# Splitting index transfers and respacing side work in a gated cross-attention kernel with table-decoded FFN weights

## The chip, the core and the metric

The kernel runs on one core of one Trainium2 chip. Its engines are TensorE (PE in the profile; PEld is its weight load), VectorE (DVE), ScalarE (ACT), GpSimd (POOL) and SyncE (SP), which only issues DMAs. The metric is the device time of one execution in microseconds (us).

## The reference

1024 tokens (4 x 256) of width C = 256; the context has 1024 rows as well.

```python
# attention: 16 heads of 16; q, k, v and the probabilities are rounded to 8-bit grids
q = fq(scale * (layernorm(x) @ Wq + bq)); k, v = fq(ctx @ Wkv + bkv)
attn = fq_unsigned(softmax(q @ k.T))
x = x + tanh(g_xattn) * ((attn @ v) @ Wp + bp)
# FFN: its three matrices are given as indices into a table of 16 values
Wg, Wu = lut[gate_idx], lut[up_idx]      # 688 x 256 each
Wd = lut[down_idx]                       # 256 x 688
y = layernorm(x)
x = x + tanh(g_ffn) * ((silu(y @ Wg.T) * (y @ Wu.T)) @ Wd.T)
```

## The kernel before

**Units.** After a prologue (keys, values, the first queries) the kernel is a loop over 128 units: NT = 8 token tiles of 128 rows times H = 16 heads, unit u = 16 t + h. Each unit is one head's scores for 128 tokens against 1024 keys. TensorE makes them in a PSUM bank of 128x1024 (L1000), VectorE takes the row's extreme (L812, `max_unit`), ScalarE the exponential into a pair buffer (L627, `exp_unit`), SyncE transposes a pair of units by DMA (L333, `transpose_probs`), and TensorE multiplies by V (L1026, `times_v`), six units later. Every engine runs its own list of instructions in order and waits on semaphores. Until unit 34 (`TRIPLE`) there are two score banks and three pair buffers: the exponential of unit u needs the landed transpose of pair u/2 - 3, and the scores of unit u the exponential of unit u - 2. From then on there are three banks and six buffers.

**Side work.** `beside(u)` on each engine does what is not attention: the decoding of the FFN weights in units 1 to 32; the projection of attention and the layernorm of tile t - 1 late in tile t; the FFN of tile t - 2 in tile t (gate and up products at heads `GU`, the down product at heads 14 and 15). The queries of tile n are projected in unit 2 (n = 1) or 16 (n - 2) + 12.

**Decoding.** The indices of a matrix (m = 0 gate, 1 up, 2 down) are cast to 16 bits by ScalarE (`indices_to_16_bits`), stored to DRAM (`keep_indices`, L346) and loaded back replicated over partitions (`spread_indices`, L356): 16 rows of 11008 columns become 128 partitions, in three DMAs a call. There are 30 pieces: 9 for each of the first two matrices (1280 columns, the last 768) and 12 for the third, of which the first six read columns 0 to 5504 and the last six read from 5504 on. For piece i VectorE compares the columns with two values (L803, `mark_places`, in unit i + 1), TensorE turns the marks into weights (L1089, unit i + 2), ScalarE copies them out (L636, unit i + 3), GpSimd adds three parts (L475, L477). The third matrix shares its `spread` buffer with the first.

**SyncE's list** sets the order of the transfers: spread call (0, 0), four key transposes, the transpose of the queries of tile 0, the indices of matrices 1 and 2, call (0, 1), two transposes of V, and then, unit by unit, the pair transposes with the calls of `SPREADS` between them. Call (m, c) is part c of matrix m: the first part has `HEAD_COLS` = 5120, 5120 and 5504 columns, the second the rest.

**Newton.** The second layernorm of a tile takes 1/sqrt from a bit guess on VectorE (`guess_rstd2`) and three Newton steps on GpSimd (`newton`), for the last tile on VectorE (`invert_std2`).

Of the kernel before, what the change touches and what calls it, by code (L numbers as in the profile page):

```python
# [6 lines left out]
def gated_cross_attention_and_lut_ffn(  # L7
# [23 lines left out]
    P = 128  # L31
# [31 lines left out]
    NP = len(PIECES)  # L63
    PARTS = PG * CC * IR
# [12 lines left out]
    with ExitStack() as ctx:  # L77
# [85 lines left out]
        var2 = sb("var2", [P, 1], fp32)  # L163
        bits2 = sb("bits2", [P, 1], i32)
        rs = [sb(f"rs{i}", [P, 1], fp32) for i in range(4)]
        nt1 = sb("nt1", [P, 1], fp32)
        nt2 = sb("nt2", [P, 1], fp32)
# [46 lines left out]
        in_spread = [[sem(f"in_spread{m}_{c}") for c in range(2)] for m in range(MATS)]  # L214
# [16 lines left out]
        def residual_slot(t):  # L231

            return 13 if t < NT - 1 else 12

# [47 lines left out]
        SPREADS = {3: (1, 0), 7: (1, 1), 11: (2, 0), 17: (2, 1)}  # L282
        HEAD_COLS = (4 * PG * C, 4 * PG * C, IC // 2)
# [14 lines left out]
        def _(sp):  # L298
# [50 lines left out]
            def spread_indices(m, c):  # L349
# [3 lines left out]
                cols = slice(0, HEAD_COLS[m]) if c == 0 else slice(HEAD_COLS[m], IC)  # L353
# [17 lines left out]
            for m in V_ORDER:  # L371
                transpose_v(m)
            for u in range(NU):
# [19 lines left out]
        def _(pool):  # L393
# [85 lines left out]
            def newton(p):  # L479
                pool.wait_ge(s["magic_ready"], p + 1)  # L480
                n = 9 * p
                for i in range(3):
                    a, b = rs[i], rs[i + 1]
                    if i:
                        pool.wait_ge(s["newton_step"], n + 3 * i)
                    pool.tensor_scalar(nt1[:, :], a[:, :], a[:, 0:1], var2[:, 0:1], ALU.mult, ALU.mult).then_inc(s["newton_step"], 1)  # L486
                    pool.wait_ge(s["newton_step"], n + 3 * i + 1)
                    pool.tensor_scalar(nt2[:, :], nt1[:, :], -0.5, 1.5, ALU.mult, ALU.add).then_inc(s["newton_step"], 1)
                    pool.wait_ge(s["newton_step"], n + 3 * i + 2)
                    pool.tensor_scalar(b[:, :], a[:, :], nt2[:, 0:1], 1.0, ALU.mult, ALU.mult).then_inc(s["newton_step"], 1)  # L490
                pool.wait_ge(s["newton_step"], n + 9)
# [15 lines left out]
            def beside(u):  # L507
# [3 lines left out]
                if h == XBIAS:  # L511
                    pool.tensor_tensor(x_sb[:, t, :], x_sb[:, t, :], bp_sb[:, :], ALU.add).then_inc(s["xbias_ready"], 1)
# [37 lines left out]
            pool.wait_ge(s["xn_ready"], NT)  # L550
# [6 lines left out]
        def _(act):  # L557
# [107 lines left out]
            def beside(u):  # L665
# [3 lines left out]
                if 1 <= u < X_GROUPS:  # L669
                    store_xnT(u)  # L670
                if u < X_GROUPS - 1:
                    if u == 0:
                        act.wait_ge(s["shift_ready"], 2)
# [546 lines left out]
```

## Time and profile before

| | |
|---|---|
| median of 3 runs | 301.27 us (300.85 to 302.54) |
| the profiled execution | 303.22 us, span 301.1 us, mean granted clock 0.846 |
| PE / DVE / ACT / POOL busy | 244.7 / 242.7 / 206.7 / 157.1 us |
| queue q1 (all of SyncE's DMAs but few) | 54.24 MB, 90.6% of 16 engines' span |

A row of the profile gives a start or a count, a duration, the engine, the line, and out<-in by tile names. A bracket behind a row is the time that the engine sat idle before it, with who ended it. For SyncE the duration is that of the issue: it is long when the queue doesn't take the descriptors. Rows of like instructions are merged with a count; a merged row can begin with the first and end with the last of them.

### The profile page before, as it was taken

The numbers are of one execution on the slowest core, as the hardware profiler recorded it, in microseconds if no ns is written. First come the engines' busy times: TensorE is split into PE (matmuls) and PEld (weight loads), VectorE is DVE, ScalarE is ACT, GpSimd is POOL, SyncE is SP. The second block draws the span as 40 slices with busy tenths as digits, with TensorE's granted clock in tenths as the row PEclk, the third lists the DMA queues.
The fourth block names the chain that finished last, engine by engine and source line by source line (L and its number), as shares of the span: only waits on it lengthen the run. The fifth ranks groups of instructions, "written<-read, shape, count | busy, mean of one in ns | idle before, by whom it ended". The sixth has DMA issues, their size and how long they took to land. (4 is left out here: it accounts for less than half of the span.)

```text
span 301.1 us, 7209 instructions
## 1 busy us (share of the span) xinstructions
PE 244.7 (81%) x2672; PEld 170.8 (57%) x2672; DVE 242.7 (81%) x496; ACT 206.7 (69%) x386; POOL 157.1 (52%) x308
## 2 busy tenths in 40 slices
PE   6998038666956739679999999899999999998976
PEld 5753015443634426447657667566756666676965
DVE  3598983999999959858899899799899899873342
ACT  0354059766766657767979979969988989965222
POOL 1458260586378423595367458438448533544320
PEclk9999555855565557659999999999999999999799
DMA  7659998999999999586999999999999999988001
GB/s 264 198 204 206 207 346 204 269 195 227 226 223 172 225 199 168 110 167 151 168 180 242 187 214 179 194 215 193 229 204 179 224 216 195 177 191 158 2 0 35
DMA packets 166550, 56.79 MB, mean 189 GB/s; under 512 B 161522, under 2 KB 164724, under 8 KB 165748
## 3 DMA queue, kind: packets, MB, share of 16 engines
q1 hardware_dynamic: 163936, 54.24, 90.6%
q10 hardware_dynamic: 2580, 2.10, 2.1%
q8 instruction: 21, 0.34, 0.5%
q14 instruction: 13, 0.11, 0.1%
HBM read 13.85 MB, written 2.11 MB: 53 GB/s over the span
## 5 line engine op out<-in xcount | busy, mean ns | idle before, releaser
L812 DVE TENSOR_SCALAR_CACHE_REDUCE ctxT_sb<-S 128x1024 f16<-128x1024 f32 x128 | 152.7, 1218 | 23.3 <-PE S L1000 23.0
L627 ACT ACTIVATE work<-S,ebias 128x1024 uint16<-128x1024 f32 x80 | 88.8, 1113 | 41.2 <-DVE ctxT_sb L812 34.4
L1000 PE MATMUL S<-keysT,qT 64*128 64x512 f16 x256 | 56.3, 439 | 29.5 <-ACT work L627 17.7
L627 ACT ACTIVATE spread<-S,ebias 128x1024 uint16<-128x1024 f32 x48 | 53.1, 1112 | 4.6 <-DVE ctxT_sb L812 4.0
L1000 PEld LDWEIGHTS S<-keysT,qT 64*128 64x128 f16 x256 | 12.4, 95 | 48.9 <-ACT work L627 23.4
L501 POOL TENSOR_TENSOR vT<-vT 128x256 f32<-128x256 f32 x21 | 15.3, 729 | 42.7 <-ACT vT L661 42.7
L803 DVE TENSOR_SCALAR marks<-spread,group_sb 128x1280 bf16<-128x1280 bf16 (+3 forms) x60 | 35.1, 626 | 2.9 <-PE S L1089 2.8
L475 POOL TENSOR_TENSOR parts<-parts 128x160 f32<-128x160 f32 (+3 forms) x30 | 15.5, 516 | 32.2 <-ACT parts L636 26.7
L1058 PE MATMUL B<-yT,wg 128*128 128x128 f32 x144 | 26.2, 307 | 2.5 <-issue 1.8
L1089 PE MATMUL S<-pickers,marks 128*128 128x48 bf16 (+1 forms) x536 | 24.0, 205 | 0.5 <-DVE marks L803 0.4
L1058 PEld LDWEIGHTS B<-yT,wg 128*128 128x128 f32 x144 | 19.6, 197 | 7.2 <-issue 3.6
L1089 PEld LDWEIGHTS S<-pickers,marks 128*128 128x128 bf16 (+1 forms) x536 | 21.3, 111 | 4.0 <-DVE marks L803 2.0
L1058 PE MATMUL B<-yT,wu 128*128 128x128 f32 x144 | 22.7, 281 | 0.0
L1026 PEld LDWEIGHTS A<-vint,spread 128*128 128x128 f16 x384 | 13.2, 96 | 12.2 <-issue 11.9
L1058 PEld LDWEIGHTS B<-yT,wu 128*128 128x128 f32 x144 | 19.8, 199 | 0.0
L1026 PE MATMUL A<-vint,spread 128*128 128x16 f16 x384 | 16.7, 170 | 3.0 <-ACT oT L643 2.3
L1070 PE MATMUL B<-wd,vT 128*128 128x256 f32 x72 | 18.5, 393 | 0.0
L486 POOL TENSOR_SCALAR nt<-rs,var 128x1 f32<-128x1 f32 x21 | 7.2, 343 | 19.3 <-DVE rs L839 17.8
L505 POOL TENSOR_TENSOR vT<-vT 128x256 f32<-128x256 f32 x21 | 15.3, 727 | 1.7
L627 ACT ACTIVATION_READ_ACCUMULATOR work<-S,ebias 128x1 f32 x80 | 15.8, 197 | 0.0
L636 ACT COPY parts<-S 128x480 f32<-128x480 f32 (+3 forms) x30 | 15.3, 508 | 0.0
L1026 PE MATMUL A<-vint,work 128*128 128x16 f16 x224 | 10.0, 172 | 6.5 <-ACT oT L643 5.0
(158 smaller groups left out, 452.3 us busy)
## 6 DMA issues: line engine op xcount, KB each, us to landing
spread<-idx_dram SPq DMA_DIRECT2D x2, 736.0 KB
spread<-idx_dram SPq DMA_DIRECT2D x4, 368.0 KB
spread<-idx_dram SPq DMA_DIRECT2D x2, 688.0 KB
spread<-idx_dram SPq DMA_DIRECT2D x4, 344.0 KB
spread<-idx_dram SPq DMA_DIRECT2D x2, 640.0 KB
spread<-idx_dram SPq DMA_DIRECT2D x4, 320.0 KB
idx_dram<-idx SPq DMA_DIRECT2D x3, 344.0 KB, 7.5
ctxT_sb<-ctxT SPq DMA_DIRECT2D x2, 512.0 KB, 3.9
```

Source lines behind the costliest of these rows:

```text
L475: pool.tensor_tensor(part(0), part(0), part(1), ALU.add).then_inc(s["sum_step"], 1)
L501: pool.tensor_tensor(gu[:, 1, :], gu[:, 0, :], gu[:, 1, :], ALU.mult).then_inc(s["gated_ready"], 1)
L505: pool.tensor_tensor(h, h, gu[:, 1, :], ALU.mult).then_inc(s["h_ready"], 1)
L627: nc.scalar.activation(probs[pair_buffer(p)][:, j, :], score_buffer(u)[:, :], ACT.Exp, bias=ebias[u % 3][:, :], scale=-1.0, accum_out=psum ...
L636: nc.scalar.copy(parts[i % 2][0:rows, :, 0:cols], decode_bank(i)[0:rows, 0:3 * PARTS].rearrange("p (e c) -> p e c", e=3)[:, :, 0:cols]).th ...
L803: last = nc.vector.tensor_scalar(target, source, group_sb[:, v:v + 1], None, ALU.is_equal)
L812: nc.vector.tensor_scalar(junk[:, u % 2, :], score_buffer(u)[:, :], math.log(PMAX), None, ALU.add, ALU.min, accum_out=ebias[u % 3][:, :]). ...
L1000: last = nc.tensor.matmul(score_buffer(u)[:, c * HALF:(c + 1) * HALF], qT[t % 2][c * R:(c + 1) * R, h, :], keysT[c * R:(c + 1) * R, h, :], ...
L1026: last = nc.tensor.matmul(O[:, h * D:(h + 1) * D], probsT[pair_buffer(p)][:, j, i, :].bitcast(fp16), vint[:, i, h * D:(h + 1) * D], start= ...
L1058: last = nc.tensor.matmul(bank[:, half + j * P:half + (j + 1) * P], w[:, k, c * P:(c + 1) * P], yT[:, k, :], start=(k == 0), stop=(k == CC ...
L1070: last = nc.tensor.matmul(down_bank(p), h[:, c * P:(c + 1) * P], wd[:, c, :], start=(c == 0), stop=(c == FCH - 1))
L1089: last = nc.tensor.matmul(target, hot[i % HOTS][v][:, first:first + rows], pickers[:, v, :, :], start=(v == 0), stop=(v == VP - 1))
```

## The change

Calls of `spread_indices` become smaller and more: three parts for matrix 0 (2560, 3840 and 4608 columns; the last is issued behind the V transposes, ahead of pair 0), four for matrix 1 (2560, 2560, 2560, 3328) and four for matrix 2 (2752 each). `mark_places` waits for all parts up to the end of its piece. Normalising x (`norm_x`), its transposes and copies (`X_UNITS`), and the two casts of indices (`TO_16_BITS`) move to other units. GpSimd no longer waits for all of x ahead of the loop, but in unit 6 of each tile for that tile. The first gate and up product waits for the weights of two matrices, the first down product for all. A Newton step has two operations with a factor -0.5 folded into `half2`.

```diff
+    CHUNKS = ((0, 2 * PG * C, 5 * PG * C, IC),
+              (0, 2 * PG * C, 4 * PG * C, 6 * PG * C, IC),
+              (0, IC // 4, IC // 2, 3 * IC // 4, IC))
+    SPREADS = {3: (1, 0), 5: (1, 1), 7: (1, 2), 9: (1, 3), 12: (2, 0), 15: (2, 1), 18: (2, 2), 21: (2, 3)}
+        X_UNITS = {1: 1, 6: 2, 10: 3, 14: 4}
+        TO_16_BITS = {0: 1, 2: 2}
-        SPREADS = {3: (1, 0), 7: (1, 1), 11: (2, 0), 17: (2, 1)}
-        HEAD_COLS = (4 * PG * C, 4 * PG * C, IC // 2)
...
# SyncE
-                cols = slice(0, HEAD_COLS[m]) if c == 0 else slice(HEAD_COLS[m], IC)
+                cols = slice(CHUNKS[m][c], CHUNKS[m][c + 1])
...
             for m in V_ORDER:
                 transpose_v(m)
+            spread_indices(0, 2)
...
# GpSimd: newton
-                    pool.tensor_scalar(nt1[:, :], a[:, :], a[:, 0:1], var2[:, 0:1], ALU.mult, ALU.mult).then_inc(s["newton_step"], 1)
...
-                    pool.tensor_scalar(nt2[:, :], nt1[:, :], -0.5, 1.5, ALU.mult, ALU.add).then_inc(s["newton_step"], 1)
...
-                    pool.tensor_scalar(b[:, :], a[:, :], nt2[:, 0:1], 1.0, ALU.mult, ALU.mult).then_inc(s["newton_step"], 1)
+                    pool.tensor_scalar(nt1[:, :], a[:, :], a[:, 0:1], half2[:, 0:1], ALU.mult, ALU.mult).then_inc(s["newton_step"], 1)
...
+                    pool.tensor_scalar(b[:, :], nt1[:, :], 1.5, a[:, 0:1], ALU.add, ALU.mult).then_inc(s["newton_step"], 1)
...
                 if h == XBIAS:
+                    pool.wait_ge(s["xn_ready"], t + 1)
...
-            pool.wait_ge(s["xn_ready"], NT)
...
# ScalarE
-                if 1 <= u < X_GROUPS:
-                    store_xnT(u)
-                if u < X_GROUPS - 1:
-                    if u == 0:
-                        act.wait_ge(s["shift_ready"], 2)
-                    norm_x(range(*x_group(u + 1)))
-                if u + 1 in (1, 2):
-                    indices_to_16_bits(u + 1)
+                if u in X_UNITS:
+                    store_xnT(X_UNITS[u])
+                if u + 1 in X_UNITS and u:
+                    norm_x(range(*x_group(X_UNITS[u + 1])))
+                if u in TO_16_BITS:
+                    indices_to_16_bits(TO_16_BITS[u])
...
+            act.wait_ge(s["shift_ready"], 2)
+            norm_x(range(*x_group(1)))
             for u in range(NU):
                 exp_unit(u)
                 beside(u)
...
# VectorE: mark_places, guess_rstd2 (invert_std2 is changed as newton is)
-                dve.wait_ge(in_spread[m][0], 16 * len(SPREAD_PARTS))
-                if at[1] * F >= HEAD_COLS[m] if m == 2 else (at + n) * C > HEAD_COLS[m]:
-                    dve.wait_ge(in_spread[m][1], 16 * len(SPREAD_PARTS))
+                end = (at + n) * C if m < 2 else (at[1] + n) * F
+                for c, first in enumerate(CHUNKS[m][:-1]):
+                    if first < end:
+                        dve.wait_ge(in_spread[m][c], 16 * len(SPREAD_PARTS))
...
+                    nc.vector.tensor_scalar(half2[:, :], mv2[:, 1:2], -0.5, -0.5 * EPS, ALU.mult, ALU.add).then_inc(s["ln_step"], 1)
...
# TensorE
-                if 1 <= u < X_GROUPS:
-                    if u > 1:
-                        pe.wait_ge(s["xnT_stored"], u)
-                    transpose_xn(u)
+                if u in X_UNITS:
+                    if X_UNITS[u] > 1:
+                        pe.wait_ge(s["xnT_stored"], X_UNITS[u])
+                    transpose_xn(X_UNITS[u])
...
                             if p == 0:
-                                pe.wait_ge(s["weights_stored"], NP)
+                                pe.wait_ge(s["weights_stored"], len([q for q in PIECES if q[0] < 2]))
...
                     if DOWN[h][0] == 0:
                         pe.wait_ge(s["x1_ready"], t)
+                        if t == 2:
+                            pe.wait_ge(s["weights_stored"], NP)
...
-                    pe.wait_ge(s["xnT_stored"], X_GROUPS if n > 1 else 2)
+                    pe.wait_ge(s["xnT_stored"], next(g for g in range(X_GROUPS) if n < x_group(g)[1]) + 1)
```

## Rows read from the trace of the kernel before

**Rows 1.** Two stretches: busy PE, PEld, DVE, ACT, POOL; granted clock, DMA share, GB/s.
```profile
38.80:126.10 87.30, 59.45 (x857) 38.17 (x858) 76.07 (x144) 58.61 (x110) 46.53 (x86) 0.60 1.06 215
60.00:100.00 40.00, 27.46 (x446) 17.91 (x447) 39.34 (x68) 26.10 (x50) 27.10 (x47) 0.56 1.11 214
```

**Rows 2.** Waits in 40 to 126 us: who waited for whom, total, times, longest.
```profile
ACT work L627 <- DMA work<-work: 6.7, 2, 4.1
```

**Rows 3.** Timeline of SyncE's issues, 17 to 60 us: start, duration, line, operation.
```profile
19.12 2.06 SPq L356 DMA_DIRECT2D spread<-idx_dram  x3
21.23 13.86 SPq L313 DMA_TRANSPOSE keysT<-work  x4
35.13 1.57 SPq L325 DMA_TRANSPOSE qT<-qparts  x1
...
40.39 8.53 SPq L318 DMA_TRANSPOSE vint<-vTint  x2
48.96 2.17 SPq L333 DMA_TRANSPOSE work<-work  x1
```

**Rows 4.** Timeline of SyncE's issues, 64 to 118 us.
```profile
67.25 2.05 SPq L356 DMA_DIRECT2D spread<-idx_dram  x3
69.41 6.65 SPq L333 DMA_TRANSPOSE ctxT_sb<-work  x1
...
82.88 6.36 SPq L333 DMA_TRANSPOSE work<-work  x1
...
98.19 6.21 SPq L333 DMA_TRANSPOSE work<-work  x1
...
109.91 2.49 SPq L333 DMA_TRANSPOSE zq_both<-work  x1
```

**Rows 5.** Timeline of VectorE, 38 to 61 us; idle time before a row in brackets.
```profile
38.63 0.15 DVE L904 TENSOR_SCALAR tg2h<-tg 128x1 f32<-128x1 f32 x1
39.67 1.23 DVE L812 TENSOR_SCALAR_CACHE_REDUCE ctxT_sb<-S 128x1024 f16<-128x1024 f32 x1 [0.89 <-PE S L1000]
...
46.16 1.22 DVE L812 TENSOR_SCALAR_CACHE_REDUCE ctxT_sb<-S 128x1024 f16<-128x1024 f32 x1 [0.77 <-PE S L1000]
...
49.06 1.02 DVE L803 TENSOR_SCALAR marks<-spread,group_sb 128x1280 bf16<-128x1280 bf16 x2 [1.67 <-PE S L1089]
52.17 1.23 DVE L812 TENSOR_SCALAR_CACHE_REDUCE ctxT_sb<-S 128x1024 f16<-128x1024 f32 x1 [2.08 <-PE S L1000]
...
58.42 1.22 DVE L812 TENSOR_SCALAR_CACHE_REDUCE ctxT_sb<-S 128x1024 f16<-128x1024 f32 x1
```

**Rows 6.** Timeline of ScalarE, 30 to 62 us.
```profile
43.03 1.32 ACT L572 CAST idx<-wu 128x1376 bf16<-128x1376 int32 x1
```

**Rows 7.** Timeline of TensorE, 30 to 62 us.
```profile
48.78 2.06 PE L964 MATMUL A<-wq_sb,xnT 128*128 128x256 f32 x4
```

**Rows 8.** Timeline of VectorE, 98 to 142 us.
```profile
106.44 0.87 DVE L803 TENSOR_SCALAR marks<-spread,group_sb 128x1024 bf16<-128x1024 bf16 x2
110.99 1.23 DVE L812 TENSOR_SCALAR_CACHE_REDUCE ctxT_sb<-S 128x1024 f16<-128x1024 f32 x1 [3.67 <-PE S L1000]
```

**Rows 9.** Timeline of GpSimd, 96 to 150 us.
```profile
125.15 0.19 POOL L488 TENSOR_SCALAR nt<-nt 128x1 f32<-128x1 f32 x1
...
131.73 0.45 POOL L477 TENSOR_TENSOR wd<-parts 48x128 f32<-48x128 f32 x1
```

**Rows 10.** Timeline of ScalarE, 98 to 142 us.
```profile
129.99 0.37 ACT L649 COPY yT<-A 128x256 f32<-128x256 f32 x1 [1.12 <-PE A L1032]
```

**Rows 11.** Timeline of TensorE, 104 to 142 us.
```profile
132.28 1.19 PE L1058 MATMUL B<-yT,wg 128*128 128x128 f32 x4 [1.79 <-issue]
```

**Rows 12.** Timeline of VectorE, 262 to 301 us.
```profile
285.50 0.27 DVE L848 TENSOR_SCALAR nt<-rs,var 128x1 f32<-128x1 f32 x1
285.81 0.15 DVE L849 TENSOR_SCALAR nt<-nt 128x1 f32<-128x1 f32 x1
286.00 0.21 DVE L850 TENSOR_SCALAR rs<-rs,nt 128x1 f32<-128x1 f32 x1
```

More of the change, by code:

```diff
@@ L163, in gated_cross_attention_and_lut_ffn @@
         var2 = sb("var2", [P, 1], fp32)
+        half2 = sb("half2", [P, 1], fp32)
         bits2 = sb("bits2", [P, 1], i32)
@@ L166, in gated_cross_attention_and_lut_ffn @@
         nt1 = sb("nt1", [P, 1], fp32)
-        nt2 = sb("nt2", [P, 1], fp32)
         yn = sb("yn", [P, C], fp32)
@@ L213, in gated_cross_attention_and_lut_ffn @@
         kept = [sem(f"kept{m}") for m in range(MATS)]
-        in_spread = [[sem(f"in_spread{m}_{c}") for c in range(2)] for m in range(MATS)]
+        in_spread = [[sem(f"in_spread{m}_{c}") for c in range(len(CHUNKS[m]) - 1)] for m in range(MATS)]
         idx_dram = nc.dram_tensor("idx_dram", [MATS, IR, IC], bf16, kind="Internal").ap()
@@ L480, in newton @@
                 pool.wait_ge(s["magic_ready"], p + 1)
-                n = 9 * p
+                n = 6 * p
                 for i in range(3):
@@ L828, in guess_rstd2 @@
             def guess_rstd2(p, step):
-                n = 4 * p
+                n = 5 * p
                 if step == 0:
@@ L836, in guess_rstd2 @@
                 else:
-                    chain(nc.vector.tensor_scalar(var2[:, :], mv2[:, 1:2], EPS, None, ALU.add), "ln_step", n + 3)
-                    chain(nc.vector.tensor_scalar(bits2[:, :], var2[:, :].bitcast(i32), 1, None, ALU.logical_shift_right), "ln_step", n + 4)
+                    nc.vector.tensor_scalar(var2[:, :], mv2[:, 1:2], EPS, None, ALU.add).then_inc(s["ln_step"], 1)
+                    nc.vector.tensor_scalar(half2[:, :], mv2[:, 1:2], -0.5, -0.5 * EPS, ALU.mult, ALU.add).then_inc(s["ln_step"], 1)
+                    dve.wait_ge(s["ln_step"], n + 3)
+                    chain(nc.vector.tensor_scalar(bits2[:, :], var2[:, :].bitcast(i32), 1, None, ALU.logical_shift_right), "ln_step", n + 5)
                     nc.vector.tensor_scalar(rs[0][:, :].bitcast(i32), bits2[:, :], -1.0, float(0x5F3759DF), ALU.mult,
@@ L844, in invert_std2 @@
                 dve.wait_ge(s["magic_ready"], p + 1)
-                n = 0
                 for i in range(3):
                     a, b = rs[i], rs[i + 1]
-                    chain(nc.vector.tensor_scalar(nt1[:, :], a[:, :], a[:, 0:1], var2[:, 0:1], ALU.mult, ALU.mult), "last_newton", n + 1)
-                    chain(nc.vector.tensor_scalar(nt2[:, :], nt1[:, :], -0.5, 1.5, ALU.mult, ALU.add), "last_newton", n + 2)
-                    chain(nc.vector.tensor_scalar(b[:, :], a[:, :], nt2[:, 0:1], None, ALU.mult), "last_newton", n + 3)
-                    n += 3
+                    chain(nc.vector.tensor_scalar(nt1[:, :], a[:, :], a[:, 0:1], half2[:, 0:1], ALU.mult, ALU.mult), "last_newton", 2 * i + 1)
+                    chain(nc.vector.tensor_scalar(b[:, :], nt1[:, :], 1.5, a[:, 0:1], ALU.add, ALU.mult), "last_newton", 2 * i + 2)
                 dve.wait_ge(s["yT_ready"], p)
```

7 lines of the change are left out of this document (3 added, 4 removed).

## The prediction

> **What bounds the kernel now.** I read the windows by stage first [rows 1]. Over the decoding units (38.8 to 126.1 us) VectorE is busy 76.1 of 87.3 us, and between 60 and 100 us 39.3 of 40: there it sets the pace, a maximum and two comparisons a unit. But the DMA share of the same stretches is 1.06 and 1.11. The timeline of SyncE's issues says what that means: from 40.4 us one issue follows on another almost without a gap until past 112 us, and the reader should look at the durations [rows 4]. A pair transpose with nothing large ahead of it takes 2.49 us to issue (109.91); right behind a spread call it takes 6.65, 6.36 or 6.21 us, because the queue doesn't take it. So two things run nearly full in this stretch, VectorE and the queue, and the change touches both.
>
> Next, where VectorE is not busy. It sits idle 0.89 us ahead of unit 0, 0.77 + 1.67 + 2.08 us in units 3 and 4 [rows 5], while ScalarE runs casts and normalisations and TensorE a query projection; then 3.67 us ahead of unit 26 [rows 8], because the exponential of unit 24 had waited 4.1 us for a landed transpose, the longest of two such waits, 6.7 us together [rows 2]. After that comes a place where TensorE waits: the first gate product starts at 132.28 us [rows 11], just behind the last addition of the decoding on GpSimd, which ends at 131.73 + 0.45 = 132.18 [rows 9], though its other input, yT, was there at 129.99 + 0.37 = 130.36 [rows 10]. From unit 37 on the kernel is balanced, and the change hardly touches it.
>
> **The start.** The casts stay in units 0 and 2 instead of 0 and 1; of the four groups of x only the first is done near the start, the others in units 5 to 14, where a unit's VectorE work is longer than ScalarE's. Call (0, 0) is 2560 columns shorter, so the transpose of the queries, issued at 35.13 [rows 3], comes some 2.7 us earlier and no longer holds unit 0: VectorE's own work before it ends at 38.63 + 0.15 = 38.78 [rows 5], against 39.67. Gain 0.9. I then lay the units out: maxima of units 0 and 1 to 41.1, exponential 0 behind a normalisation of two tiles at about 40.4, a cast of 1.32 [rows 6], exponential 1 at 43.0, scores 3 at 44.3, maximum 3 at 44.9 (before 46.16 [rows 5]). Behind it TensorE makes the queries of tile 1, 2.06 us for the four large products alone [rows 7], so the maximum of unit 4 starts at 49.3 against 52.17, and that of unit 6 at about 54.7 against 58.42 [rows 5]. Gain 3.7 us at unit 6, 0.9 of it included. GpSimd's new wait in unit 6 stands ahead of the bias addition and of later part additions, but that tile was normalised five units before: nothing.
>
> **The queue.** What counts now is whether the queue can follow VectorE. A spread call and the transpose behind it hold it 2.05 + 6.65 = 8.7 us for 5888 columns and about 2.1 + 6.36 = 8.4 and 2.1 + 6.21 = 8.3 for 5504 [rows 4]. Less 2.49 for the transpose, that is 5.8 to 6.2 us, 1.05 us per 1000 columns. The change moves columns and removes none: (0, 0) gives 2.7 us back, (0, 1) 2048 columns or 2.2, and the new (0, 2), 4608 columns, takes 4.8 between the V transposes (40.39 to 48.92) and pair 0 (48.96) [rows 3]. So pair 0 and all behind it stand in the queue where they stood. The start's 3.7 us are given to a queue that can't use them, and it is the later spreads that show it:
> - Piece 18 (unit 19) needs calls (2, 0) and (2, 1). The second stands behind pair 7 now, where the whole first half stood ahead of pair 6. Some wait here of 2 to 5 us, for VectorE comes early; by itself it only takes back the lead.
> - Piece 24 (unit 25) needs (2, 3), which was part of the second call, issued ahead of pair 9 (98.19). It now stands behind pair 10. All that stood ahead of pair 11 before stands ahead of its end now, so it lands between 109.9 (the start of pair 11's issue) and 112.4 (its end) [rows 4]. I take 112.3, near the end, since in rows 4 a transpose gets through when the spread ahead of it is out. The comparisons of piece 24 started right at the end of maximum 25, at 106.44, and last 0.87 [rows 8]. Now they run 112.3 to 113.2, and the maximum of unit 26 starts at 113.2 against 110.99 [rows 8]: a loss of 2.2 us.
> - ScalarE's waits for landed transposes (6.7 us) go, since pairs 6 and 9 have half a call less ahead of them; that gain is inside the 110.99 that I compare with.
>
> Queued behind VectorE's wait in unit 25 is the maximum of unit 26, and so all that follows. What I don't know is the cost of a call as such. There are five calls more, with an issue of 2.05 us each. From below it is negative: the transpose behind a spread may overlap its end, so each further border could give back up to 0.5 us; from above it is half the issue, 1 us. I take 0, since issue and transfer overlap in all of rows 4; the bounds are -2.5 and +5 us for the five.
>
> The Trainium skill (DMA: Bandwidth & Descriptors, Rules for kernel authors) says to coalesce transfers, to 1 MiB or more, and in Anatomy of one DMA puts a fixed cost of about 2.0 us on each. The parts here carry 160 to 288 KB in their smaller DMAs. If that cost were not overlapped, the change would be slower; in rows 4 the issues stand back to back and the cost doesn't show.
>
> **The gate products.** With only the first 18 pieces to wait for, done about unit 21, the gate product of unit 34 waits for yT alone: 132.28 - 130.36 = 1.9, less the end of the scores ahead of it: 1.8 us. ScalarE's next step in unit 36 and the exponential of unit 37 hang on these products, so it is on the path. The wait for all weights now stands at the first down product, twelve units later, where they have long been there: nothing. Bounds: 0 (if something else is late there) to 1.9.
>
> **Newton.** On GpSimd three operations of 0.19 us [rows 9] and their gaps go from every tile, some 0.9 us; yn is then ready before TensorE comes to it, which gains 0.1 in unit 33 and nothing later, as the transpose of yn waits its turn behind other products. On VectorE an operation of about 0.15 is added per tile; with six tiles in the part where VectorE is one of several bounds I take half, +0.4 (0 to 0.9). At the end it is all on the path: a step is 0.27 + 0.15 + 0.21 with gaps of 0.04 [rows 12], three middle operations go (0.57) and half2 comes (0.12): -0.45.
>
> **Sum.** +2.2 (queue, the start's gain already eaten) - 1.8 - 0.1 + 0.4 - 0.45 = +0.25 us. Against the profiled execution's 303.22 us that is 303.5; the median of the runs, 301.27, lies 1.95 below it, so 301.5.
>
> **The rivals.**
> - *The queue follows (faster).* If small calls interleave better with transposes than one large one, (2, 3) isn't late, and VectorE's idle time goes: 0.89 + 0.77 + 1.67 + 2.08 + 3.67 = 9.1 us up to unit 26, of which the start keeps about 2.4. In full: -6.7 in place of +2.2, total -8.6, 292.6. It begins to decide where (2, 3) lands before 110.1, and a landing in the middle, 107, gives about 297. For it: ScalarE is no longer stopped by pairs behind large calls, and the transposes behind them got through in 6.2 to 6.65 us, which smaller calls shorten. Against it: the bytes are the same and the DMA share is 1.11.
> - *The calls cost (slower).* Five calls more, 1 us each: (2, 3) at 117, total +5, 306.3; with 0.6 each, 304.5. It decides from 0.3 a call on. For it: TensorE and ScalarE can't fill the hole, as their buffers are two banks.
> - *The fixed cost in full.* Every further call holds the queue for its 2.05 us of issue: +10.3, 311.8. This is the case in which the Trainium skill's rule on coalescing would decide; the back-to-back issues speak against it.
> - *The gate wait isn't worth its 1.8*, since another input of the down or gate products is late: 303.3, inside the first case's range.
>
> **How the numbers follow.** My forecast (queue-bound, near balance) 0.45, with a range of its own of 299.3 to 303.6; the queue follows 0.30; calls cost 0.21; in full 0.04. A measurement of this kernel can tell about 0.5%, 1.5 us: below 299.8 is faster, above 302.8 slower. Of the 0.45, 0.07 is faster, 0.27 same, 0.11 slower; of the 0.30, 0.28 faster and 0.02 same; the rest is slower. Faster 0.35, same 0.29, slower 0.36. The range leaves out the best end of the one and the worst of the other: 295 to 306.
>
> **What would show it.** Maximum of unit 6 near 54.7 us. In unit 19 and above all in unit 25 VectorE's comparisons wait for the DMA into `spread`, some 4 us in the latter; ScalarE's waits for landed transposes go. SyncE's issues stay back to back to past 112 us. The first gate product directly behind yT, the exponential of unit 37 within 1 us of where it was. The step most likely wrong is the landing of (2, 3): if VectorE doesn't wait in unit 25, the kernel is faster by as much as that wait would have been.

## The result and the profile after

The changed kernel takes 307.76 us (median of 4 runs, 306.08 to 309.63) where the kernel before took 301.9 beside it on the same chip (4 runs, 300.85 to 304.3). The ratio is 1.0184, 95% interval 1.0096 to 1.0273: slower, and above the forecast range of 295 to 306. The profiled execution took 308.28 us with a span of 306.5, against 303.22 and 301.1: 5.4 us more in the span. Medians are of all executions and ratios of the fast ones alone (at most 1.5% above the fastest of the same kernel), so a ratio and the medians beside it need not agree.

The windows of the changed kernel over the same two stretches come first: its decoding units, which are 9.7 us longer now, and 60 to 100 us. The columns are those of [rows 1].

```profile
37.50:134.50 97.00, 61.62 (x853) 39.86 (x853) 73.22 (x143) 58.11 (x110) 45.27 (x84) 0.55 0.99 199
60.00:100.00 40.00, 23.75 (x354) 15.68 (x351) 25.90 (x46) 21.80 (x42) 21.96 (x37) 0.54 1.03 208
```

The last row is the result in small. In these 40 us the DMA engines are as full as before (1.03 and 208 GB/s, against 1.11 and 214), but VectorE is busy 25.9 us where it had 39.3. Two things were nearly full before, and now only one is: the queue sets the pace, and VectorE waits for it.

VectorE's timeline shows the start and then the two places that the prediction named. The rows answer to [rows 5] and [rows 8]; the idle time before a row is in brackets.

```profile
36.81 0.15 DVE L910 TENSOR_SCALAR tg2h<-tg 128x1 f32<-128x1 f32 x1
38.23 1.23 DVE L819 TENSOR_SCALAR_CACHE_REDUCE ctxT_sb<-S 128x1024 f16<-128x1024 f32 x1 [1.27 <-PE S L1006]
...
47.83 1.23 DVE L819 TENSOR_SCALAR_CACHE_REDUCE ctxT_sb<-S 128x1024 f16<-128x1024 f32 x1 [1.20 <-PE S L1006]
...
53.06 1.22 DVE L819 TENSOR_SCALAR_CACHE_REDUCE ctxT_sb<-S 128x1024 f16<-128x1024 f32 x1
...
100.57 0.88 DVE L810 TENSOR_SCALAR marks<-spread,group_sb 128x1024 bf16<-128x1024 bf16 x2 [6.40 <-issue]
...
112.08 1.21 DVE L819 TENSOR_SCALAR_CACHE_REDUCE ctxT_sb<-S 128x1024 f16<-128x1024 f32 x1
...
118.80 0.88 DVE L810 TENSOR_SCALAR marks<-spread,group_sb 128x1024 bf16<-128x1024 bf16 x2 [5.50 <-DMA spread<-idx_dram]
119.60 1.22 DVE L819 TENSOR_SCALAR_CACHE_REDUCE ctxT_sb<-S 128x1024 f16<-128x1024 f32 x1
```

The maximum of unit 0 starts at 38.23 instead of 39.67, that of unit 4 at 47.83 instead of 52.17, that of unit 6 at 53.06 instead of 58.42. The start gains 5.4 us. Then VectorE stands still 6.40 us in unit 19 and 5.50 us in unit 25, both times ahead of comparisons. The maximum of unit 26 starts at 119.60 where it started at 110.99. That is 8.6 us late, and 14 us were lost since unit 6.

What the comparisons wait for is seen in SyncE's issues, which answer to [rows 3] and [rows 4].

```profile
19.59 2.08 SPq L363 DMA_DIRECT2D spread<-idx_dram  x3
21.71 11.86 SPq L320 DMA_TRANSPOSE keysT<-work  x4
33.62 1.57 SPq L332 DMA_TRANSPOSE qT<-qparts  x1
...
38.57 6.75 SPq L325 DMA_TRANSPOSE vint<-vTint  x2
45.36 2.02 SPq L363 DMA_DIRECT2D spread<-idx_dram  x3
47.43 5.95 SPq L340 DMA_TRANSPOSE work<-work  x1
...
85.67 2.13 SPq L363 DMA_DIRECT2D spread<-idx_dram  x3
87.90 3.52 SPq L340 DMA_TRANSPOSE work<-work  x1
91.52 3.00 SPq L340 DMA_TRANSPOSE ctxT_sb<-work  x1
94.61 2.04 SPq L363 DMA_DIRECT2D spread<-idx_dram  x3
...
111.55 2.45 SPq L363 DMA_DIRECT2D spread<-idx_dram  x3
114.10 4.35 SPq L340 DMA_TRANSPOSE zq_both<-work  x1
```

A call and the transpose behind it hold the queue 2.13 + 0.10 + 3.52 = 5.75 us for 2752 columns. Less 2.49 for the transpose that is 3.3 us, or 6.5 for 5504, where the old calls came to 5.8 to 6.2 for 5504 to 5888. The issue of call (2, 3) starts at 111.55. Its last packet ends at 118.24, just ahead of the comparisons at 118.80; the last packet of (2, 1) ends at 100.13, just ahead of those at 100.57.

The packets of SyncE's queue in the trace put a number on it. From the end of pair 1's transpose to the end of pair 11's, both kernels move the same tiles and the same columns, in four calls before and eight after. Before it takes 113.98 - 56.46 = 57.52 us, after it 119.85 - 59.40 = 60.45: 2.93 us for four further calls, 0.73 each. How far this figure can be trusted is seen in four experiments below that leave the calls of the kernel before as they are: their queues need 56.14 (the gate wait alone) and 57.20 us (gate and Newton), and, with the new side work, 58.30 (without the further calls) and 58.96 (the side work alone). Against the last two the changed kernel's calls cost 0.4 to 0.5 us each. At the end of pair 1 the queue is already 59.40 - 56.46 = 2.94 us late, because the new call (0, 2) stands there and the queries' transpose came only 1.5 us earlier (33.62 against 35.13). The packets of (0, 2) run from 46.73 to 53.10, 6.4 us, where the prediction had 4.8. The two delays add to the 5.9 us by which pair 11 is late.

The gate products, as in [rows 9] to [rows 11]: the copy of yT on ScalarE, and the first product.

```profile
138.62 0.37 ACT L655 COPY yT<-A 128x256 f32<-128x256 f32 x1 [0.86 <-PE A L1038]
```

```profile
139.05 1.22 PE L1064 MATMUL B<-yT,wg 128*128 128x128 f32 x4
```

The product starts 0.06 us behind the end of the copy (138.99), where it stood 132.28 - 130.36 = 1.92 behind it before. From the exponential of unit 36 to that of unit 37 it is 3.33 us instead of 5.61, so the delay falls from 8.63 to 6.35 us. To the exponential of unit 127 it falls to 5.86, and what lies behind is 0.5 shorter.

Last, the waits of 38 to 130 us, to be read against [rows 2]: who waited for whom, total, times, longest.

```profile
ACT work L633 <- DMA zq_both<-work: 9.6, 2, 5.7
DVE marks L810 <- issue: 6.9, 2, 6.4
DVE marks L810 <- DMA spread<-idx_dram: 5.5, 1, 5.5
ACT work L633 <- DMA work<-work: 5.5, 2, 3.8
ACT work L633 <- DMA ctxT_sb<-work: 2.5, 2, 1.4
```

ScalarE's waits for landed transposes did not go. They grew from 6.7 to 17.6 us.

### The profile page after: what moved, and what is told of

Read it like the earlier page. It is cut to its first block and busy times, and to the rows that moved or that the text cites. A ratio compares the mean times of both kernels' runs of the same rounds, so it can differ in the third digit from the quotient of the medians.

```text
span 306.5 us, 7224 instructions
## 1 busy us (share of the span) xinstructions
PE 244.7 (80%) x2672; PEld 171.0 (56%) x2672; DVE 239.9 (78%) x501; ACT 206.3 (67%) x386; POOL 152.6 (50%) x287
## 5 line engine op out<-in xcount | busy, mean ns | idle before, releaser
L1006 PE MATMUL S<-keysT,qT 64*128 64x512 f16 x256 | 57.1, 446 | 29.4 <-DMA qT<-qparts 15.5
L810 DVE TENSOR_SCALAR marks<-spread,group_sb 128x1280 bf16<-128x1280 bf16 (+3 forms) x60 | 32.9, 589 | 16.9 <-issue 6.9
L1095 PE MATMUL S<-pickers,marks 128*128 128x48 bf16 (+1 forms) x536 | 25.7, 211 | 6.1 <-DVE marks L810 6.1
L1095 PEld LDWEIGHTS S<-pickers,marks 128*128 128x128 bf16 (+1 forms) x536 | 22.8, 116 | 11.0 <-DVE marks L810 6.2
L494 POOL TENSOR_SCALAR nt<-rs,half 128x1 f32<-128x1 f32 x21 | 7.2, 342 | 18.8 <-DVE rs L848 17.4
L1032 PEld LDWEIGHTS A<-vint,ctxT_sb 128*128 128x128 f16 x224 | 7.8, 100 | 11.2 <-issue 8.6
```

The lines of the kernel that those rows point to most:

```text
L810: last = nc.vector.tensor_scalar(target, source, group_sb[:, v:v + 1], None, ALU.is_equal)
L1006: last = nc.tensor.matmul(score_buffer(u)[:, c * HALF:(c + 1) * HALF], qT[t % 2][c * R:(c + 1) * R, h, :], keysT[c * R:(c + 1) * R, h, :], ...
L1032: last = nc.tensor.matmul(O[:, h * D:(h + 1) * D], probsT[pair_buffer(p)][:, j, i, :].bitcast(fp16), vint[:, i, h * D:(h + 1) * D], start= ...
L1095: last = nc.tensor.matmul(target, hot[i % HOTS][v][:, first:first + rows], pickers[:, v, :, :], start=(v == 0), stop=(v == VP - 1))
```

## The experiments

All ratios are to the kernel before, run beside each on the same chip, with the 95% interval. "Unit 26" stands for the start of the exponential of unit 26 in the profiled execution: 112.26 us before, 120.86 in the changed kernel.

**Without the further calls.** The changed kernel, old calls at their old places, no call (0, 2).

```
-    CHUNKS = ((0, 2 * PG * C, 5 * PG * C, IC), (0, 2 * PG * C, 4 * PG * C, 6 * PG * C, IC), (0, IC // 4, IC // 2, 3 * IC // 4, IC))
-    SPREADS = {3: (1, 0), 5: (1, 1), 7: (1, 2), 9: (1, 3), 12: (2, 0), 15: (2, 1), 18: (2, 2), 21: (2, 3)}
+    CHUNKS = ((0, 4 * PG * C, IC), (0, 4 * PG * C, IC), (0, IC // 2, IC))
+    SPREADS = {3: (1, 0), 7: (1, 1), 11: (2, 0), 17: (2, 1)}
...
-            spread_indices(0, 2)
```

> The changed kernel with the six spread calls of before at their old places; all else stays changed. Theory Q (the queue: the further calls and the later place of the third matrix's calls cost the time): VectorE no longer waits for `spread` in units 19 and 25, the exponential of unit 26 starts within 1.5 us of the 112.3 of before, and the gains of the gate products (2.3) and of the end (0.5) stay: 297.5 to 299.5 us where before takes 301.5, ratio near 0.99. Rival R (the side work respaced, or the new order of waits, costs it; the calls are innocent): 306 or more.

Measured: 0.9979 (0.9946 to 1.0011), 301.69 us. Taking the calls back takes 2% back, the whole loss. But the 3.3 us of lead at unit 6 are gone by unit 18, and unit 26 is 1.4 us late. In VectorE's timeline of this kernel the loss shows ahead of the maximum of unit 20: it waits for scores, these for the exponential of unit 18, and that for a landed transpose.

```profile
97.64 1.23 DVE L816 TENSOR_SCALAR_CACHE_REDUCE ctxT_sb<-S 128x1024 f16<-128x1024 f32 x1 [4.13 <-PE S L1003]
```

**The calls alone.** The kernel before with the new calls and nothing else of the change.

```
+    CHUNKS = ...   (as in the change)
+    SPREADS = ...
...
+            spread_indices(0, 2)
```

> The kernel before with nothing changed but the spread calls (three, four and four, at their new places). Theory Q: all of the loss at unit 26, 8 us, and none of the gains: 308 to 310 us, ratio 1.02 to 1.03. Rival R: 301.5, no change.

Measured: 1.0243 (1.0202 to 1.0285), 308.86 us; unit 26 6.5 us late. VectorE waits in the same two places:

```profile
99.39 0.88 DVE L807 TENSOR_SCALAR marks<-spread,group_sb 128x1024 bf16<-128x1024 bf16 x2 [5.98 <-issue]
...
116.73 0.88 DVE L807 TENSOR_SCALAR marks<-spread,group_sb 128x1024 bf16<-128x1024 bf16 x2 [4.60 <-DMA spread<-idx_dram]
```

So the calls are the cause of the slowdown, by themselves, and the rest of the change gives about 0.6% back (the intervals of the two overlap). From pair 1 to pair 11 the queue needs 60.65 us, 3.13 more than before: 0.78 a call, and 1.1 against the 56.14 us of the gate wait alone, the smallest with the old calls and the old side work.

**The changed kernel, matrix 2 earlier.** Its four calls at units 10, 12, 14 and 17.

```
-    SPREADS = {3: (1, 0), 5: (1, 1), 7: (1, 2), 9: (1, 3), 12: (2, 0), 15: (2, 1), 18: (2, 2), 21: (2, 3)}
+    SPREADS = {3: (1, 0), 5: (1, 1), 7: (1, 2), 9: (1, 3), 10: (2, 0), 12: (2, 1), 14: (2, 2), 17: (2, 3)}
```

> The changed kernel with the four calls of the third matrix issued in units 10, 12, 14 and 17 in place of 12, 15, 18 and 21; the number of calls stays. Theory Q with both causes: (2, 3) stands behind pair 8 in place of pair 10, two pair transposes and one of queries (7 us) earlier, so it lands at about 111 us in place of 118; the wait in unit 25 shrinks to at most 2 us, but the pairs stand later by the cost of the calls: 301 to 303 us. If only the place costs and calls are free: 297.5 to 299.5. Rival R: 307, no change.

Measured: 0.9976 (0.9942 to 1.001), 301.76 us; unit 26 3.25 late. VectorE's wait in unit 25 is gone, though this kernel has all the further calls. What is left of the delay at unit 26 stands as waits of ScalarE for landed transposes (10.9, 6.5 and 3.0 us). The time is that of the kernel without the further calls (0.9979), and the queue needs 58.98 us from pair 1 to pair 11, beside 58.30 and 58.96 with the old calls and the same side work. So at these places the further calls cost nothing that the runs can tell: the full loss takes both, more calls and late places. (Two of the calls, in units 9 and 10, have no transpose between them here.)

**The place alone.** The kernel before, its two calls of matrix 2 at units 12 and 21.

```
-        SPREADS = {3: (1, 0), 7: (1, 1), 11: (2, 0), 17: (2, 1)}
+        SPREADS = {3: (1, 0), 7: (1, 1), 12: (2, 0), 21: (2, 1)}
```

> The kernel before, with the two calls of matrix 2 at units 12 and 21 instead of 11 and 17: the place alone, with no further call. By the step of the prediction that priced the late place (the last call ends at 112.3, so the marks of unit 25 start at 113.2 instead of 111.0), the exponential of unit 26 starts 2 to 3 us later (the last call is now twice as long as the last one of the changed kernel, about 2 us more), total 303.5 to 306. Theory P (the place does not matter since later transposes fill the gap): 301.3 to 302.5. Theory C (calls, not places, made the changed kernel slow): at most 3 us of the 6.5 that the kernel with only the new calls lost are seen here.

Measured: 1.005 (1.0007 to 1.0094), 306.01 beside 304.02 us; unit 26 3.6 late. The wait is there, without one call more:

```profile
113.77 0.88 DVE L803 TENSOR_SCALAR marks<-spread,group_sb 128x1024 bf16<-128x1024 bf16 x2 [3.81 <-issue]
```

The last call's data end at 113.20 here (104.17 before), and at 118.24 in the changed kernel. The late place is a cost of its own, at unit 26 somewhat above the 2.2 us of the prediction; but the last call is twice as long here.

**Twice the calls, in the same places.** The kernel before, each call as two halves back to back.

```
-                for rows, groups, first in SPREAD_PARTS:
+                for cols, (rows, groups, first) in [(q, r) for q in (slice(a, (a + b) // 2), slice((a + b) // 2, b)) for r in SPREAD_PARTS]:
```

> The kernel before with each spread call cut in two by columns, issued back to back: the same places and bytes, 36 DMAs in place of 18. It measures the cost of a call by itself. Theory Q, about 1 us a call: pair 9 has five calls more ahead of it, lands 5 us later, and the exponential of unit 24 with it: 304 to 307 us. If only the place counts: within 1 us of 301.5.

Measured: 1.01 (1.0055 to 1.0146), 305.95 us. Its queue needs 58.16 us from pair 1 to pair 11, 0.64 more for twelve further DMAs; with the same twelve at places of their own it was 2.93 and 3.13. Against the least of the kernels with the old calls and old side work (56.14) it would be 2.0 and, for the calls alone, 4.5. Either way the DMAs cost less back to back than at places of their own. That the rest is paid at the border between a call and a transpose fits this, but no run isolates it. The time as a whole, 1%, is more than the delay in its profile explains (1.6 us at unit 26, 1.1 at unit 127); that stays open.

**The bytes.** The changed kernel, calls of matrices 1 and 2 with half of their columns; the rest of `spread` keeps zeros or old indices, so the up and down weights are not the reference's.

```
-                cols = slice(CHUNKS[m][c], CHUNKS[m][c + 1])
+                cols = slice(CHUNKS[m][c], CHUNKS[m][c + 1] if m == 0 else (CHUNKS[m][c] + CHUNKS[m][c + 1]) // 2)
```

> The changed kernel with each of the eight calls of matrices 1 and 2 carrying the first half of its columns; the other half is left out (GpSimd zeroes the buffer of matrix 1 in the prologue), so the up and down weights are wrong. The number and the places of the calls stay. Theory Q (time in the queue goes by columns, 1.1 to 1.3 us per 1000, plus up to 1 us a call): 11000 columns less, the queue gives back 11 to 13 us by unit 25, VectorE's waits in units 19 and 25 go, the exponential of unit 26 starts at 104 to 108 us, total 293 to 296 us. If a call costs mostly as such (2 us whatever its size): the exponential of unit 26 near 118, total above 304.

Measured: 0.9975 (0.9933 to 1.0018), 305.37 us, above the 293 to 296 expected, with a start that is 8.7 us longer, as GpSimd clears `spread` in it. From the exponential of unit 0 to that of unit 26 it is 69.97 us, against 81.36 in the changed kernel and 71.32 before. That is 11.4 us less than in the changed kernel. From the end of pair 1 to that of pair 11, where the bytes are halved and the number and places of the calls are not, the queue needs 52.65 us instead of 60.45: 7.8 us come from the bytes. The other 3.6 fall mostly ahead of pair 1, where no bytes were taken out, and go with the later start. So the queue is the bound in this stretch, by its bytes above all.

**From another queue.** The changed kernel with the old six calls, four of them issued by ScalarE in units 6, 8, 11 and 16.

```
-                if u in SPREADS:
-                    spread_indices(*SPREADS[u])      (SyncE)
+                if u in ACT_SPREADS:
+                    spread_on_act(*ACT_SPREADS[u])   (ScalarE)
```

> The changed kernel with the old six calls, of which the four of matrices 1 and 2 are issued by ScalarE (after units 6, 8, 11 and 16) and so go through its queue, beside the pair transposes instead of ahead of them. Same bytes on the same 16 engines. Theory H (the loss is in the order: a transpose stands behind the slow end of a spread, where part of the engines work): units 16 to 26 run up to 4 us earlier, 296 to 299 us. Theory B (bytes alone count): as the one with the same calls from SyncE, 301.0 to 302, plus up to 1 us for ScalarE's issues.

Measured: 1.0404 (1.0345 to 1.0463), 316.39 us. No theory had this. SyncE's issues in this kernel show it:

```profile
56.33 3.54 SPq L339 DMA_TRANSPOSE zq_both<-work  x1
60.33 15.73 SPq L339 DMA_TRANSPOSE work<-work  x1
76.16 6.62 SPq L339 DMA_TRANSPOSE ctxT_sb<-work  x1
...
102.07 10.75 SPq L339 DMA_TRANSPOSE zq_both<-work  x1
```

Issued beside the other queue's calls, transposes take 15.73 and 10.75 us to issue where one behind a call in the same queue takes 6.2 to 6.65 [rows 4]. The transfers share the same DMA engines, busy 1.23 in 60 to 76 us at only 182 GB/s, and the transposes, of 256-byte packets, come off worst beside packets of 10 to 12 KB. The Trainium skill (DMA: Bandwidth & Descriptors, Issuing engines are not separate DMA queues) says that DMAs of all engines run on the same 16 DMA engines and interleave. The trace agrees: packets of both queues are in flight at once in these stretches.

**Two DMAs a call.** A call has one DMA of 16 rows (64 partitions) and two of 8 rows (32). In the call of 82.1 to 89.1 us before, 13 to 17 packets of it are in flight from 82.6 to 84.5, and 8 from 85.5 to 88. The Trainium skill (DMA: Bandwidth & Descriptors, Why a DMA increments its semaphore by 16 and not by 1) states that a DMA uses the largest number of engines, up to 16, that divides the slowest dimension of both its sides. For 8 rows that is 8. The trace agrees. So I made each call of two DMAs of 16 rows, in the kernel before and in the changed one.

```
-        SPREAD_PARTS = ((slice(0, IR), slice(0, VG // 2), P // 4),
-                        (slice(0, IR // 2), slice(VG // 2, VG), 0),
-                        (slice(IR // 2, IR), slice(VG // 2, VG), 3 * P // 4))
+        SPREAD_PARTS = ((slice(0, IR), slice(0, VG // 2), 0),
+                        (slice(0, IR), slice(VG // 2, VG), P // 2))
```

> The kernel before, its six spread calls unchanged in place and columns, but each made of two DMAs of 64 partitions (16 rows by 4) in place of one of 64 and two of 32 (8 rows by 4). The bytes are the same; pickers and group numbers follow the new places. In the trace of the kernel before, the call of 82.1 to 89.1 has packets on 16 DMA engines until 84.3 and on 8 from 85.3 to 88.5: half of the bytes take about 4.5 of 7 us. Theory U (the time of a call is set by the half of the engines that its two small DMAs use): a call of 5504 columns takes 3.7 to 4.4 us instead of 6.9, one of 2752 columns 2.0 to 2.5, the queue gives back 9 to 12 us before unit 26; the exponential of unit 26 starts at 104 to 109 (112.3 before), PE, VectorE and the transposes of pairs set it then; total 294 to 298. Theory W (a call is limited by the bytes it writes, whichever engines carry them): calls stay at 6.9 us, total 301 to 303. The rule that names the number of engines is in the Trainium skill, DMA: Bandwidth & Descriptors, Why a DMA increments its semaphore by 16 and not by 1: 8 rows would have 8 engines and 16 rows 16.

> The changed kernel, with the same calls of two DMAs of 64 partitions each, on 16 engines. Theory U: a call of 2752 columns takes 2.0 to 2.5 us instead of 3.8 to 4.2, one of 1376 columns 1.2 to 1.6 instead of 2.1 to 2.5; the wait of VectorE of 6.4 us in unit 19 and that of 5.5 us in unit 25 go; the further calls then cost less than 0.6 us each; the exponential of unit 26 starts at 104 to 109 (120.9 in the changed kernel), total 292 to 297, below the kernel of the same layout with the old calls by 0 to 3 for the gate and the tail. Theory F (about 1 us of each call is fixed and has nothing to do with the engines): each call keeps about 1 us above its bytes, total 298 to 302. Theory W: 307 to 309.

Measured: in the kernel before 1.0115 (1.0066 to 1.0165), 306.87 us, unit 26 5.1 late; in the changed one 1.0039 (1.0003 to 1.0075), 304.82, unit 26 5.8 late. The theory of the half-used engines fell: with packets on all 16 engines a call of 5504 columns takes 7.14 us (6.95 before), and a packet of 11008 bytes takes 0.835 us (median) where it took 0.419. Over its whole length a call of 1.41 MB moves about 200 GB/s in both forms. That isn't a fixed limit, though. In the kernel before, the windows have 331 GB/s at 83.5 to 84.5 us, with 16 packets of the call in flight, and 171 GB/s at 86 to 88 with 8; the new form has 226 GB/s at 88 to 92, with 16. Why 16 engines carry less in the new form than in the first part of the old one is not shown.

What is lost with it is a bit of overlap. Before, packets of pair 6's transpose start at 84.46, beside the call, but only 260 of its 2048 before 88.4. In the new form the transpose starts at 92.19, and its issue takes longer (this kernel's SyncE, against 6.36 in [rows 4]):

```profile
86.09 7.54 SPq L332 DMA_TRANSPOSE work<-work  x1
```

From pair 1 to pair 11 the old calls need 61.28 us in this form (57.52 before), but the new ones 58.86 (60.45 in the changed kernel). For the whole calls the form is worse, for the smaller ones better. In the changed kernel in this form the transpose of pair 6 begins at 88.01, 1.65 us before the last packet of its call of 3.97 us; in the kernel before in this form it begins 1.1 us before the end of a call of 7.14, so smaller calls overlap more per column. Whether that is all of the difference stays open.

**The same form with the old calls**, gate, Newton and side work of the change.

```
-    CHUNKS, SPREADS, spread_indices(0, 2) of the change
+    CHUNKS = ((0, 4 * PG * C, IC), (0, 4 * PG * C, IC), (0, IC // 2, IC))
+    SPREADS = {3: (1, 0), 7: (1, 1), 11: (2, 0), 17: (2, 1)}
+        SPREAD_PARTS = ((slice(0, IR), slice(0, VG // 2), 0), (slice(0, IR), slice(VG // 2, VG), P // 2))
```

> The changed kernel with the old six calls at the old places and the two-DMA layout: gate, Newton and ScalarE's side work of the change beside a queue that is no longer full. Theory U: the 3 to 4 us of lead at unit 6 are kept, since the queue no longer eats them; 1.5 to 3 us below the kernel before of the same layout for the gate and the tail, and up to 3 more for the lead: total 290 to 295. Against the changed kernel with the two-DMA layout this tells what five more calls cost when each uses 16 engines: 0 to 3 us. Theory F: this one is 4 to 5 us faster than the changed kernel with that layout. Theory W: 301.5 to 302.5, as with the old calls in the old layout.

Measured: 0.9959 (0.9919 to 0.9999), 303.28 beside 304.02 us. Against the kernel before in this form it is 3.6 us by the medians (306.87) and 1.5%, 4.7 us, by the ratios. Gate and tail are 2.6 of them; whether the rest is the lead isn't shown. The kernel with the new calls in this form is 0.8% slower than this one, where in the old form the new calls cost 2%.

**The gate wait alone**, in the kernel before.

```
-                                pe.wait_ge(s["weights_stored"], NP)
+                                pe.wait_ge(s["weights_stored"], len([q for q in PIECES if q[0] < 2]))
...
+                        if t == 2:
+                            pe.wait_ge(s["weights_stored"], NP)
```

> The kernel before with only the wait of the gate products changed (two matrices, and all of them ahead of the first down product). Up to unit 36 nothing moves; the exponential of unit 37 comes 1.8 to 2.3 us earlier and the end with it: 299.5 to 300.5 where before takes 301.7, ratio 0.993 to 0.995. Rival: the time is given back at the first down product, ratio 1.000.

Measured: 0.9908 (0.9873 to 0.9943), 301.1 beside 302.6 us. Its first product no longer waits for the last addition (131.74 + 0.45):

```profile
130.44 1.22 PE L1058 MATMUL B<-yT,wg 128*128 128x128 f32 x4
```

The exponential of unit 37 comes 2.08 us earlier and that of unit 127 2.06: the gain stays to the end.

**The side work alone**, in the kernel before: ScalarE's casts and normalisations at the change's units.

```
+        X_UNITS = {1: 1, 6: 2, 10: 3, 14: 4}
+        TO_16_BITS = {0: 1, 2: 2}
```

> The kernel before with only the side work moved (normalisations, transposes and copies of x, casts, GpSimd's wait). Theory Q (the queue carries the pairs from unit 10 to 25 whatever the start did): the exponential of unit 6 is 2 to 4 us earlier, those of units 18 to 26 are where they were within 1 us, total ratio 0.997 to 1.003. Rival V (VectorE is the bound and the lead is kept): the lead of 3 us reaches the end, ratio 0.99.

Measured: 1.0008 (0.997 to 1.0047). The exponential of unit 6 is 3.1 us earlier and that of unit 18 3.6 later than before: the lead is worth nothing behind this queue.

**Combinations.** The changed kernel with two DMAs a call and matrix 2 early; the same calls, gate and Newton with the old side work; the kernel before with gate and Newton alone.

```
     (first and second)
+        SPREAD_PARTS = ((slice(0, IR), slice(0, VG // 2), 0), (slice(0, IR), slice(VG // 2, VG), P // 2))
+    SPREADS = {3: (1, 0), 5: (1, 1), 7: (1, 2), 9: (1, 3), 10: (2, 0), 12: (2, 1), 14: (2, 2), 17: (2, 3)}
     (third: the gate's lines above, and of Newton)
-                    pool.tensor_scalar(nt2[:, :], nt1[:, :], -0.5, 1.5, ALU.mult, ALU.add).then_inc(s["newton_step"], 1)
```

> The changed kernel with two DMAs a call and the calls of matrix 2 at units 10, 12, 14 and 17. If place and form of the calls cost independently: the early places gave 2.0% (1.0184 to 0.9976) and the two DMAs 1.4% (1.0184 to 1.0039), so 0.980 to 0.985 of the kernel before, 297 to 299 us beside 303. If both remove the same wait (VectorE's, in unit 25, for the last call), the later of the two brings nothing: 0.994 to 1.000.

> The same calls (two DMAs each, early places for matrix 2), gate and Newton, but with ScalarE's side work where it was before. Theory Q (the earlier start of 3 to 4 us at unit 6 is lost in the queue): same time as the changed kernel with these calls, within 0.5 us. Theory L (with room in the queue the lead is kept at least in half): 1.5 to 3 us slower than that one.

> The kernel before with the gate wait and the Newton step in two operations, and nothing else of the change. Gate alone gave 0.9908 (2.1 us less from unit 37 on); the tail is 0.45 to 0.5 us shorter in the profile of the changed kernel. Sum: 0.988 to 0.991, 0.3 to 0.6 us below the gate alone. If the Newton step on GpSimd pulls the later y-transposes ahead in every tile, another 0.5 us at unit 80 and beyond: 0.986.

Measured: 0.9952 (0.9918 to 0.9986), 300.67 us; 0.9979 (0.9943 to 1.0014), 301.72; 0.9929 (0.9898 to 0.996), 300.41, all beside 302.44. The first two differ in the side work alone, by 0.3% with overlapping intervals: they are 4.4 and 2.9 us ahead at unit 6, 2.9 and 3.6 late at unit 16, and 1 us apart at most from unit 26 on. Early places and two DMAs don't add up (0.9976 and 1.0039 singly, 0.9952 together). Gate with Newton doesn't tell from gate alone (0.9908). Gate alone and gate with Newton are the fastest of all runs: 0.7 to 0.9% below the kernel before and 2.5 to 2.7% below the changed one (the ratios divided by 1.0184).

## Why the prediction was wrong

The mechanism was right, the landing of (2, 3) and the wait in unit 25; its size was not. The queue's term of the sum had +2.2 us at unit 26 and measured 8.6. The step had the landing at 112.3, and the packets say 118.24.

- **The step that failed is the cost of a call as such, taken as 0.** It is 0.73 us in the changed kernel and 0.78 with the calls alone (0.4 to 1.1 by the other kernels with the old calls), about within the stated bounds of -0.5 to +1, and it is the rival "the calls cost", which had 0.21 and gave 306.3 for 1 us a call (306.5, if the +5 is put on the forecast of 301.5 as the +3 for 0.6 a call is). Four calls between pairs 1 and 11 are 2.93 of the 5.9 us by which the step missed. The argument for 0 was that issue and transfer overlap in all of rows 4. They do; but the transfers took longer, which the issues don't show, and of the two quantities I looked at the issues alone. The same twelve further DMAs cost 0.64 us back to back and 2.93 between transposes. How much of it reaches the end depends on the places: with matrix 2 earlier the same calls were as fast as the old ones (0.9976 and 0.9979).
- **The second half of the miss** lies before pair 1. I let (0, 2) be paid for by 2.7 + 2.2 us given back, which left pair 0 in the queue where it stood. The queries' transpose came 1.5 us earlier instead of 2.7, (0, 2) took 6.4 us instead of 4.8, and pair 1 ended 2.94 us late. The price of 4.8, 1.05 us per 1000 columns, was read off issues (one of them wrongly: the call ahead of the 6.36 took 2.24 us and not 2.1). Some of the 2.94 is this execution's: the kernel with matrix 2 earlier is the same program up to unit 10 and has 1.80 at pair 1.
- **The way to the landing held some luck.** 112.3 was read off the end of pair 11's issue (109.91 + 2.49), but that pair's packets ended at 113.98. In the changed kernel (2, 3) ends 1.61 us ahead of pair 11, and 113.98 - 1.61 is 112.4 again: without the two delays the figure would have been right, but not by its own working.
- **The late place** (+2.2 at unit 26) was right as a cost of its own: with the old calls at units 12 and 21, unit 26 is 3.6 us late and the kernel 0.5% slower.
- **The start** (3.7 us at the maximum of unit 6) came out at 5.4, and that the queue would eat it was right: the old calls with the new side work lose it by unit 18.
- **The wait in unit 19** was put at 2 to 5 us and taken as giving back the lead only; it was 6.40.
- **ScalarE's waits for landed transposes** should have gone and became 17.6 us. The pairs stand in the same full queue.
- **The gate** (-1.8) gave 2.28 in the changed kernel and 2.08 alone.
- **Newton**: the steady part (+0.4) did not show; the delay shrinks by 0.7 from unit 48 to unit 127 in the changed kernel, and with gate and Newton alone it changes by 0.06. The tail was forecast at -0.45 and measured at -0.5; among executions whose last products ran at the same clock, the kernels with the new Newton step have a tail that is 0.3 to 0.7 us shorter.

The forecast sum with measured sizes: 8.6 at unit 26 (instead of 2.2), -2.3 for the gate, -0.5 up to unit 127, -0.5 in the tail give 5.3, and the span grew by 5.4. The fixed cost in full (+10.3, 311.8 us) did not come true: 0.4 to 1.1 us of each call's 2.05 were paid. In direction the Trainium skill's rule on coalescing (DMA: Bandwidth & Descriptors, Rules for kernel authors) held in the changed kernel, in the one with the calls alone and in that with each call halved; with matrix 2 earlier, the same bytes in more DMAs were no slower. The 2.0 us that the prediction takes from Anatomy of one DMA stand there for DMAs issued from GpSimd, and those of the calls are issued by SyncE.

## What to carry to other kernels

When a DMA queue is as full as the engine that it feeds, count its time in transfers and not in issues: bytes over a measured rate, plus something for every further copy between transposes (here 0.4 to 1.1 us a call), and look there first when a change "only" splits or moves transfers. Ask of each moved transfer which instruction needs it first: here the same further calls cost 2% with the last of them late and nothing that can be told with it earlier. A lead won ahead of such a queue is worth nothing until the queue has room. The cheap gain here was a wait that asked for more than it needed; try such a part alone, for in the whole change it was hidden.

## What the runs showed of the hardware

- The copies from DRAM into `spread` (5504 columns, 1.41 MB) take 6.95 us when half of their bytes go by DMAs of 8 rows and 7.14 when all go by DMAs of 16 rows, about 200 GB/s either way. A packet of 11008 bytes takes 0.419 us in the one form and 0.835 in the other (medians). Inside a call the rate is not constant: 331 GB/s at 83.5 to 84.5 us and 171 at 86 to 88 in the kernel before.
- While the DMAs of 8 rows run, a transpose next in the queue can start beside them, but it gets little: in the kernel before, 260 of the 2048 packets of pair 6 start between 84.46 and 88.4 us.
- Transposes beside another queue's large packets take 10.75 and 15.73 us to issue instead of 6.2 to 6.65.
- The last products before the final tile's residual run at a mean granted clock of 0.57 to 0.68 (mostly the lower level, 1.2 GHz) in seven of the 17 profiled executions, over the 4 us ahead of that residual, and at 1.00 (2.4 GHz) in ten. VectorE's wait for them follows: 4.05 to 4.15 us in the seven and 2.49 in the ten. TensorE is busy all of these 4 us either way; in the 4 us ahead it was busy 2.79 and 2.39 in the two kernels shown, at 0.97 and 1.00. The windows of the kernel with the gate wait alone, and of that with gate and Newton (their columns are those of [rows 1]):

```profile
278.00:282.00 4.00, 4.00 (x21) 3.77 (x20) 0.27 (x1) 1.38 (x3) 0.91 (x2) 0.61 0.00 0
```

```profile
278.00:282.00 4.00, 4.00 (x33) 3.85 (x32) 1.86 (x8) 1.63 (x4) 1.83 (x3) 1.00 0.02 4
```

And the residual that waits for them, in the same order:

```profile
281.73 0.48 DVE L826 SCALAR_TENSOR_TENSOR x_sb<-B,tg,x_sb 128x256 f32<-128x256 f32 x1 [4.14 <-PE B L1051]
```

```profile
279.97 0.48 DVE L824 SCALAR_TENSOR_TENSOR x_sb<-B,tg,x_sb 128x256 f32<-128x256 f32 x1 [2.49 <-PE B L1048]
```

The 1.65 us between these waits are not from the edit, since the kernel with matrix 2 early has 2.49 and the one without the further calls 4.14. So a span of one profiled execution (296.7 and 299.1 here) can differ by more than two edits do, while the medians of these two kernels, 300.41 and 301.1 us, lie 0.7 apart. Parts of less than 2 us have to be read at a fixed place in the middle of the trace, or over many runs.
